# One transformer layer on one core: the steps in which VectorE computes the lower parts of the next image's x

### Which function is being tuned?

```python
q, k, v = heads(x @ w_q + b_q), heads(x @ w_k + b_k), heads(x @ w_v + b_v)
bias = (dist_bias[dist_idx] + dir_bias[dir_idx]).transpose(2, 0, 1)
scores = einsum('bhid,bhjd->bhij', q, k) / sqrt(64)
attn = softmax(scores + bias[None], axis=-1)
ctx = einsum('bhij,bhjd->bhid', attn, v)          # back to (B, S, 512)
attn_out = layer_norm(ctx @ w_o + b_o + x, ln1_g, ln1_b)
h = gelu(attn_out @ w1 + b1)
out = layer_norm(h @ w2 + b2 + attn_out, ln2_g, ln2_b)
```

### What does the change do?

Of the four lower parts of the next x, the first goes to step 7 of head 5, the second takes the place that the first had, the third that of the second, the fourth that of the third. In step (5, 7) it comes on VectorE after `add_bias` and `spread_max`, ahead of the first look at head 7 and of `add_bias` of step (6, 0). Nothing is added or left out. The upper parts stay where they are.

```diff
         UPPER_X = {(5, 1): 0, (5, 3): 1, (5, 6): 2, (6, 2): 3}
-        LOWER_X = {(6, 7): 0, (7, 0): 1, (7, 1): 2, (7, 2): 3}
+        LOWER_X = {(5, 7): 0, (6, 7): 1, (7, 0): 2, (7, 1): 3}
```

### Where does the old version spend its time?

The page is one execution under the profiler, slowest core; times in us unless marked ns, Lnnn a source line. Parts: engine busy times, 40 slices in busy tenths (PEclk is TensorE's granted clock), DMA queues, the critical chain, the costliest instruction groups (busy, mean ns, idle before and its releaser), DMA issues. The chain is left out here.

```text
span 3487.7 us, 48717 instructions
## 1 busy us (share of the span) xinstructions
PE 3300.7 (95%) x15762; PEld 2673.5 (77%) x15762; DVE 1963.3 (56%) x3030; ACT 1763.0 (51%) x2277; POOL 1924.0 (55%) x1137
## 2 busy tenths in 40 slices
PE   6899999999999999999999689999999999999998
PEld 4677767767777777677677488888888888888886
DVE  3675775766766757857667744444444444444443
ACT  2675775775756757757757543332223333322332
POOL 2685776776766857767767634344333333433331
PEclk9999999999999999999999899999999999999999
DMA  6663453544543534535445321111111111111110
GB/s 175 114 147 77 104 131 91 139 95 97 137 98 85 145 77 104 129 93 139 97 100 132 111 67 46 41 41 42 48 36 36 36 45 41 41 45 45 36 30 16
DMA packets 127786, 288.52 MB, mean 83 GB/s; under 512 B 34070, under 2 KB 57878, under 8 KB 127510
## 3 DMA queue, kind: packets, MB, share of 16 engines
q1 hardware_dynamic: 119562, 269.33, 30.7%
q10 hardware_dynamic: 8032, 16.82, 2.1%
HBM read 163.33 MB, written 36.08 MB: 57 GB/s over the span
## 5 line engine op out<-in xcount | busy, mean ns | idle before, releaser
L471 POOL TENSOR_TENSOR p_lo<-probs,p_hi 120x900 fp32r<-120x900 f32 (+1 forms) x512 | 1085.5, 2133 | 456.2 <-ACT p_hi L591 406.1
L725 DVE TENSOR_TENSOR probs<-st,bias 120x900 f32<-120x900 f32 (+1 forms) x512 | 556.3, 1091 | 268.2 <-PE st L898 218.4
L710 DVE CUSTOM_DVE_ANT_0 st<-st,bias 120x900 f32<-120x900 f32 x512 | 561.8, 1105 | 231.4 <-PE st L871 221.1
L1341 ACT ACTIVATE g<-h_ps,b_col 128x384 f32<-128x384 f32 (+1 forms) x304 | 175.7, 578 | 971.2 <-PE h_ps L1531 971.2
L1424 DVE TENSOR_TENSOR h_lo<-g,h_hi 128x384 fp32r<-128x384 f32 (+1 forms) x304 | 213.0, 701 | 755.4 <-ACT h_hi L1346 751.1
L585 ACT ACTIVATE probs<-probs 120x900 f32<-120x900 f32 (+1 forms) x512 | 486.0, 949 | 178.3 <-DVE probs L725 174.5
L591 ACT ACTIVATE p_hi<-probs 120x900 fp32r<-120x900 f32 (+1 forms) x512 | 490.7, 958 | 45.1 <-ACT probs L585 3.1
L1164 POOL TENSOR_TENSOR res<-res,g_row 128x512 f32<-128x512 f32 (+1 forms) x111 | 152.5, 1402 | 474.0 <-PE z_ps L1519 460.3
L1545 PE MATMUL y_ps<-w_hi,h_hi 128*128 128x512 f32 (+1 forms) x912 | 366.6, 402 | 3.5 <-DVE h_lo L1424 2.4
L1545 PE MATMUL y_ps<-w_hi,h_lo 128*128 128x512 f32 (+1 forms) x912 | 359.7, 394 | 0.0
L1545 PE MATMUL y_ps<-w_lo,h_hi 128*128 128x512 f32 (+1 forms) x912 | 359.0, 394 | 0.0
(11 more groups left out here) (136 smaller groups left out, 6062.5 us busy)
## 6 DMA issues: line engine op xcount, KB each, us to landing
bias<-skew SPq DMA_DIRECT2D x256, 210.9 KB, 4.7
w_qk<-qk_weights SPq DMA_DIRECT2D x60, 512.0 KB, 5.4
q_hi<-q_hi SPq DMA_DIRECT2D x128, 225.0 KB, 3.9
x_lo<-x_t SPq DMA_DIRECT2D x32, 450.0 KB, 5.5
k_hilo<-k_padded SPq DMA_DIRECT2D x64, 225.0 KB, 2.8
k_hi<-k_padded SPq DMA_DIRECT2D x64, 225.0 KB, 4.5
k_hilo<-qk_lo SPq DMA_DIRECT2D x64, 225.0 KB, 3.7
q_lom<-qk_lo SPq DMA_DIRECT2D x64, 225.0 KB, 4.3
```

What stands on the lines that cost most here:

```text
L471: nc.gpsimd.tensor_tensor(p_lo[0:m, s % LO_RING], probs[0:m, s % FULL_RING], p_hi[0:m, s % HI_RING].bitcast(F32), ALU.subtract).then_inc(l ...
L710: nc.vector.tensor_tensor_reduce(a, a, window(h, TILE, top), 1.0, -3e38, ALU.add, ALU.max, maxima[:, t:t + 1]).then_inc(maxed, 1)
L725: nc.vector.tensor_tensor(halves(probs[0:m, s % FULL_RING, :]), ring[HELD["S", s]][0:m, :, 0:HALF], window(h, m, top), ALU.add).then_inc(b ...
```

### What were the times without the change?

| what | value |
|---|---|
| time, median of 3 runs | 3493.03 us (3490.39 to 3494.22) |
| profiled execution: its own time | 3489.38 us |
| its span | 3487.7 us |
| PE busy | 3300.7 us (95%) |
| DVE busy | 1963.3 us (56%) |
| ACT busy | 1763.0 us (51%) |
| POOL busy | 1924.0 us (55%) |
| L725 DVE, adding the bias | x512, mean 1091 ns |
| L731 DVE, lower part of a block of x | x32, median 2155 ns |
| PE at L846 (projection) waiting for DVE x_lo L731 | 2.2 us, 3 times |
| from 486.5 to 507.0 us (20.5 us, head 6 of image 1): busy | PE 20.09, DVE 18.03, ACT 18.42, POOL 17.17 |
| from 507.0 to 522.0 us (15.0 us, head 7, steps 0 to 3): busy | PE 11.88, DVE 14.34, ACT 10.06, POOL 9.08 |

### What was predicted before the run?

TensorE was taken to bound heads 5 and 6, VectorE head 7, steps 0 to 3. Terms: 12 - 2 - 2.4 = +7.6 us, about 3501 us, range 3489 to 3508.

### Faster or slower?

The kernel needs nearly the same time, 0.38% more.

| | before | after |
|---|---|---|
| time, median | 3490.29 us (3487.51 to 3494.92, 8 runs) | 3503.48 us (3498.59 to 3507.13, 8 runs) |
| ratio | | 1.0038, 95% interval 1.0029 to 1.0047 |
| profiled execution, span | 3487.7 us | 3501.6 us |
| mean granted TensorE clock, profiled execution | 0.986 | 0.982 |

What follows compares the result with a forecast made beforehand.

Steps and rivals of the forecast that it cites:

- The slip of head 6: Part in (5, 7) delays the bias of (6, 0) and TensorE by 1.8 - 0.26 = about 1.5 us; 8 images, +12 us.
- The wait of 2.4 us in step (7, 2) stays: Head 7: one lower part still precedes each bias of (7, 0) to (7, 2), so TensorE's 2.42 us wait stays.
- The last part's wait of 0.70 us goes, about 2 us: Step (7, 3): the part behind (7, 2) goes, and TensorE's 0.7 us wait with it, in three of seven images.
- The last image: Nothing is projected there and VectorE paces head 7, so the whole 2.4 us of the removed part are saved.
- The strongest way to the other side: Buffers absorb head 6's slip, the (7, 2) wait shrinks by two us in seven images: about 3477 us; faster: 0.11.

Runs made afterwards that it cites:

- The early half of the change alone: Kernel before, with the first lower part moved from (6, 7) to (5, 7), the other three left in place: 3504.21 us, ratio 1.0043.

### Why was the prediction right, and where it was short?

Step (h, t) below is step t of head h, and a lower part is one of the four subtractions by which VectorE splits the next image's x.

The main cause of the measured outcome, +13.2 us, is the lower part put into step (5, 7). It stands on VectorE ahead of the first look at head 7 and of the bias of step (6, 0), and makes head 6 longer by 1.43 to 1.50 us in each of eight images, 11.7 us in all. With that part left out, and the rest of the change kept, head 6 took 20.53 us as before and the kernel 3488.2 us against 3490.8 (ratio 0.9992, 0.9983 to 1.0002). The changed kernel stands at 1.0038, so the part in (5, 7) is worth about 0.46%, 16 us, with an uncertainty of some 5 us; 11.7 of them are the longer head 6, and the rest is within the uncertainty.

- **The slip of head 6.** The forecast was that the bias of (6, 0), ScalarE's exponential, its copy of head 5's context and TensorE's first values of head 6 all move by about 1.5 us and that the slip stays: 12 us. The trace after shows it link by link: ScalarE idle 1.52 us ahead of that exponential, TensorE waiting 1.18 us for the copy and 0.64 us for a score buffer, the head 1.47 us longer on average. That the 1.5 us of the forecast fitted so well is in part luck, for two small errors cancel. The forecast took 1.8 us for the part, which held VectorE for 1.97 us (2.05 us by its own row), as GpSimd's subtraction ended later here; and 0.26 us of idle time as the room for it, where 0.46 us fell away: the bias of (6, 0) came 1.47 us behind the start of the first look in the kernel before, and 1.01 us behind it in the changed one. The chain accounts for the whole slip, but a place off it isn't free. With the part behind the first look that follows the bias of (6, 1), head 6 still took 21.6 us: TensorE no longer waited for the copy, but for a first look of VectorE, which had too little idle time left in the head. There the part cost 1.1 us per image, in (5, 7) 1.5.
- **The wait of 2.4 us in step (7, 2) stays.** Right, but for a wrong reason. The forecast counted the parts ahead of the bias additions of head 7 and found as many as before. With the first part in (5, 7) and none in (6, 7), so that one part stood ahead of the bias of (7, 1) and not two, the wait was 2.42 us all the same. What sets it is the one part in (7, 0), which ends 0.95 us behind GpSimd's subtraction: there it took 2.98 us in place of 2.35. With 8 columns of it the wait was 1.48 us, without it none.
- **The last part's wait of 0.70 us goes, about 2 us.** The wait went: TensorE had it in three of seven images before, the three in which its clock didn't fall at step (7, 2), and in none after. Without a fall that is worth some 0.9 us: from `spread_max` of head 7 to that of the next head 0 (L717, once per head) image 1 took 59.90 us before, and the changed kernel 59.05 us in the one image without a fall. In the images with a fall nothing was gained (60.3 to 60.6 us before, 60.4 to 60.6 after in images 1 to 5). Over seven images the two traces differ by 2.0 us, as forecast, but that is luck: in the one before, image 2 lost 1.7 us more than its neighbours to a fall of double length.
- **The last image.** The forecast gave it the whole 2.4 us. From `spread_max` of head 7 to the first matmul of the next stage it was 48.09 us before and 47.54 after: 0.55 us. So this term was too large by about 1.9 us. Before, VectorE is busy without a gap up to its last bias; after, it has the time of the part left and spends it on a wait of 2.69 us, which the trace puts down to a lower part of GpSimd:

```profile
1973.36 1.10 DVE L725 TENSOR_TENSOR probs<-st,bias 120x900 f32<-120x900 f32 x1 [2.69 <-POOL p_lo L471]
```

- **What the sum left out.** TensorE's granted clock. In some images it falls from 2.4 to 1.2 GHz for about 3.4 us at the wait in (7, 2) or at the start of head 0, and some 1.5 us are lost each time; the trace of the middle of the kernel has 6 such stretches before (one of double length) and 11 after. Head 0 took 177.5 us in images 1 to 6 before and 182.2 after, +4.6 us, by three falls more. In these two traces the pieces are +11.7 (head 6), -2.0 (from head 7 to the next head 0), -0.5 (the last image) and +4.6 (head 0), 13.8 us in all; the spans differ by 13.9. The start of image 0 (+2.5) and the stages behind attention (-2.0) differ too and nearly cancel. So the forecast of +7.6 us was short of +13.2 by falls of the clock, for which it had no term, and by the term of the last image. How much of the falls is due to the change stays open: the mean clock over the timed runs was 0.983 after and 0.986 before, but the mean clock is a poor measure of time. Over 17 runs of the kernel before on one chip the two go together (correlation -0.85, 1.5 us for each 0.001), over 19 runs of it on another chip hardly (-0.14, 0.2 us).
- **The strongest way to the other side** was that VectorE comes to head 7 one part lighter and the wait of 2.4 us shrinks. The early half of the change alone, which gives just that, took 3504.2 us against 3488.1 (ratio 1.0043): nothing came back.

What stays open: why the clock fell more often in the changed kernel. The wait ahead of the falls is as long as before (2.41 us). Of 42 such waits in six kernels 30 were followed by a fall, between four and six of seven in each kernel, and one trace of each can't tell a rate of four from one of six. The mean clock of the timed runs, lower in each kernel with the wait and a changed order (0.983 to 0.985), speaks for a real but small difference. No run aimed at it.

The Trainium skill has the rule behind the part that ends with GpSimd's subtraction, in "SBUF — State Buffer", section "SBUF: two separate sides": a VectorE operation with two SBUF inputs and a GpSimd operation that reads SBUF contend for a shared port pair, which is an exclusive lock; whichever starts first has it for its whole instruction, and the other is blocked. The traces agree, nearly: parts of 900 columns end 0.94 to 0.96 us behind GpSimd's end, where one alone takes 1.08 us, and those of 8 columns 0.02 to 0.03 us behind it.

### What carries over to other kernels?

In these traces a tensor-tensor operation of VectorE on two SBUF operands has no length of its own beside a busy GpSimd: it ends with GpSimd's instruction plus nearly its time alone (0.95 us of 1.08 for 900 columns). Read it so, and look for places where that end comes early. Before moving work out of a crowded stretch, see whether it costs anything there; the part in (6, 7) was free, since the next one waited for GpSimd anyhow. And look first for a wait of TensorE behind which its clock falls: here taking 0.9 us off the wait of 2.4 us (8 columns of the part in (7, 0), the others left out) moved the ratio from 1.0038 to 0.9985, some 18 us, where seven times 0.9 is 6.5. The six falls of the clock that went with it are some 9 us more; the rest is within the uncertainty of the two ratios.

### What did the runs show of the hardware?

- VectorE's subtraction of two SBUF tensors runs behind GpSimd's, not beside it. 128x900 elements took 1.08 us alone (at the start of the kernel) and 1.35 to 3.0 us in attention where GpSimd's had begun first; 128x8 took 1.03 to 1.53 us there. In the eight traces 223 parts of 900 or 896 columns that began during a subtraction of GpSimd ended 0.94 to 0.96 us behind its end, and 16 of 8 columns 0.02 to 0.03 us behind it. The wait stands in the length of VectorE's row, not in the idle time before it. Additions with one operand in PSUM (L725) kept their 1.08 to 1.10 us throughout.
- It works the other way too. With the early half of the change alone, GpSimd's next subtraction was caught behind VectorE's part and took 2.66 us in place of 2.14:

```profile
516.25 2.66 POOL L471 TENSOR_TENSOR p_lo<-probs,p_hi 120x900 fp32r<-120x900 f32 x1 [0.26 <-ACT p_hi L591]
```

- A wait of TensorE of 2.4 us in an otherwise busy stretch was followed in 30 of 42 cases by a granted clock of 0.50, that is 1.2 GHz, for about 3.4 us (twice for 6.8 us); a wait of 1.48 us in none of seven. A long wait isn't needed, though: at the start of head 0, where TensorE waits about 1.0 to 1.3 us and 1.2 us later 0.5 us, the clock fell in two of six images in the trace before and in five of six after.
